# W2's quads made in the order B12, B21, B11, B22; the last product's first group loaded earlier; a store moved in SP's list

## What was changed

The four folds of a second-stage quad are made in another order: B12 (row 0), B21 (row 1), B11 (row 0), B22 (row 1), so that the two blocks which are not stored are evicted first. ScalarE's wait for the store of the quad two before stands at the third eviction instead of the first. A row's buffer is now free after the third (row 0) and fourth (row 1) fold instead of the second and fourth. In SP's list the store of activations stands after the loads that belong to a unit's first two positions, the last product's group 0 stands ahead of the rest of unit 126 (group 1 stays at the end of unit 127), and the first piece of Wv is loaded ahead of the first rows of x.

```diff
+            load_wv(0)
             load_x(0)
-            load_wv(0)
 ...
                 if n >= 3:
-                    eng.wait_ge(fold_full, 256 + 2 * (n - 3) + 2)
+                    eng.wait_ge(fold_full, 256 + 4 * ((n - 3) // 2) + 3 + (n - 3) % 2)
 ...
             for u in range(NU):
-                if u % 2 == 0 and u >= 2:
-                    store_hid(u // 2 - 1)
+                if u == NU - 2:
+                    load_group(0)
                 if u == F2_UNITS[0] - 1:
                     for n in range(3):
                         load_t1(n)
-                for f in folds(u):
-                    n = (f - 257) // 2 + 3
-                    if f >= 256 and f % 2 == 1 and n < 2 * HT:
-                        load_t1(n)
+                for pos in range(7):
+                    if pos == 2 and u % 2 == 0 and u >= 2:
+                        store_hid(u // 2 - 1)
+                    for f in fold_at[u][pos]:
+                        n = 2 * ((f - 256) // 4) + f % 4 + 1
+                        if f >= 256 and f % 4 >= 2 and n < 2 * HT:
+                            load_t1(n)
 ...
-                if u >= NU - 2:
-                    load_group(u - NU + 2)
+                if u == NU - 1:
+                    load_group(1)
 ...
                     if j == 0 and n >= 2:
                         eng.wait_ge(fsum, 4 * (n - 1))
+                    if j == 2 and n >= 2:
                         eng.wait_ge(ws_out[n % 2], 16 * (n // 2))
 ...
-                    eng.activation(out=blocks(wsb)[:, base + (1, 0, 2, 8)[j], :], in_=src, func=AF.Copy,
+                    eng.activation(out=blocks(wsb)[:, base + (0, 8, 1, 2)[j], :], in_=src, func=AF.Copy,
                                    scale=float(1.0 / np.sqrt(H))).then_inc(ev2, 1)
 ...
-                    row, right = ((0, 0), (0, 1), (1, 1), (1, 0))[j]
+                    row, right = ((0, 1), (1, 0), (0, 0), (1, 1))[j]
```

## The computation

```python
# x: [8, 2048, 2048] f32; Wq, Wk: [64, 2048]; Wv, Wo: [2048, 2048]
# W1, W3: [8192, 2048]; W2: [2048, 8192]
xn = layernorm(x)
# attention: every one of 16 heads has the same scores, rank 64
a = softmax((xn @ Wq.T) @ (xn @ Wk.T).T)
attn = concat_heads(a @ v_head) @ Wo.T          # v = xn @ Wv.T
# FFN
h = silu(xn @ W1.T) * (xn @ W3.T)
h = fwht(h)                                     # Walsh-Hadamard over 8192, / sqrt(8192)
out = x + attn + h @ W2.T
```

## The kernel as it stood

| what | before |
|---|---|
| profiled execution, time | 3271.16 us |
| its span (slowest core) | 3269.6 us (3237.7 to 3269.6) |
| PE busy / VectorE / ScalarE | 96% / 43% / 26% |
| second transform's folds (L1157 from `t1b`), first and last start | 1381.3 and 2227.8 us, 256 folds |
| load of a row into `t1b`, issue to landing, min/median/max | 2.5/4.7/14.5 us |
| TensorE waiting for the first Wv cast (L453) | 5.7 us, once |

### Profiler output for the unedited kernel

The page is one execution under the profiler, slowest core; times in us unless marked ns, Lnnn a source line. Parts: engine busy times, 40 slices in busy tenths (PEclk is TensorE's granted clock), DMA queues, the critical chain, the costliest instruction groups (busy, mean ns, idle before and its releaser), DMA issues.

```text
span 3269.6 us, 41698 instructions; the slowest of 8 cores (3237.7 to 3269.6 us)
## 1 busy us (share of the span) xinstructions
PE 3149.0 (96%) x14592; PEld 1417.7 (43%) x14592; DVE 1402.7 (43%) x1770; ACT 839.8 (26%) x1201; POOL 956.4 (29%) x609
## 2 busy tenths in 40 slices
PE   7999999999999999999988989999899999999999
PEld 3544444444444444444433434444344444444444
DVE  2537253555555554566666676675111110111111
ACT  2544012444344444333333333332000000000000
POOL 3120223554636464444443443443000000000000
PEclk9999999999999999999999999999999999999999
DMA  8765526989877787567767667664999979887861
GB/s 285 249 210 181 177 81 148 210 201 207 198 192 198 206 193 207 181 193 211 227 201 216 187 197 244 203 221 133 300 320 286 296 277 287 252 256 244 262 226 69
DMA packets 316473, 705.92 MB, mean 216 GB/s; under 512 B 76784, under 2 KB 205808, under 8 KB 278640
## 3 DMA queue, kind: packets, MB, share of 16 engines
q1 hardware_dynamic: 189664, 513.95, 50.9%
q10 hardware_dynamic: 103424, 138.43, 12.3%
q0 software_dynamic: 23184, 50.87, 10.1%
HBM read 525.44 MB, written 197.13 MB: 221 GB/s over the span
## 4 chain that ended last, share of the span: by engine, by line
PE 84%; DMA 6%; DVE 4%; SPq 2%; issue 2%; ACT 1%; ACTq 0%; POOL 0%; DVEq 0%; POOLq 0%
PE ps L1202 40%; PE ps L1229 28%; PE ps L1053 7%; PE ps L1021 6%; PE ps L1157 3%; DMA s_ws<-wsb 3%; SPq L401 2%; DMA raw<-w 1%; DMA wof<-wo 1%; DVE wsb L606 1%; DVE wsb L608 1%; DVE wsb L604 1%; DVE wsb L601 1%; DMA wvf<-wvb_ 0%; DMA t1b<-s_t 0%
## 5 line engine op out<-in xcount | busy, mean ns | idle before, releaser
L1202 PE MATMUL ps<-xq,wset 128*128 128x512 bf16 x7168 | 1649.3, 382 | 21.9 <-DVE sil L703 9.4
L1202 PEld LDWEIGHTS ps<-xq,wset 128*128 128x128 bf16 x7168 | 703.9, 98 | 881.9 <-issue 52.0
L1229 PE MATMUL ps<-db,da 128*128 128x512 bf16 x4480 | 969.9, 380 | 16.4 <-DMA db<-s_ws 16.3
L1229 PEld LDWEIGHTS ps<-db,da 128*128 128x128 bf16 x4480 | 438.6, 98 | 547.6 <-issue 21.3
L484 POOL TENSOR_TENSOR wset<-raw 128x1024 bf16<-128x1024 f32 x128 | 304.6, 2389 | 884.7 <-PE ps L1202 643.0
L779 DVE TENSOR_TENSOR acc<-acc,ps 128x1024 f32<-128x1024 f32 x96 | 113.4, 1218 | 870.8 <-PE ps L1229 806.3
L498 POOL TENSOR_TENSOR wset<-raw 128x1024 bf16<-128x1024 f32 x128 | 313.0, 2467 | 3.8 <-PE ps L1202 3.2
L1021 PE MATMUL ps<-wob,wvb 128*128 128x512 bf16 x1024 | 230.9, 385 | 23.8 <-POOL wob L441 15.8
L952 ACT ACTIVATE wsb<-ps 128x512 bf16<-128x512 f32 x256 | 149.6, 597 | 282.5 <-PE ps L1157 167.9
L941 ACT ACTIVATE t1ev<-ps 128x512 bf16<-128x512 f32 x256 | 152.2, 595 | 270.1 <-PE ps L1157 270.0
L553 POOL DMA_DIRECT2D acc<-x x32 | 16.8, 530 | 540.4 <-DMA out<-acc 359.2
(11 more groups left out here) (75 smaller groups left out, 1913.5 us busy)
## 6 DMA issues: line engine op xcount, KB each, us to landing
db<-s_ws SPq DMA_DIRECT2D x70, 2048.0 KB, 14.0
raw<-w SPq DMA_DIRECT2D x128, 1024.0 KB, 9.3
s_hs<-hid SPq DMA_DIRECT2D x64, 896.0 KB, 6.4
s_ws<-wsb ACTq DMA_DIRECT2D x64, 896.0 KB, 6.5
da<-s_hs SPq DMA_DIRECT2D x56, 1024.0 KB, 10.1
w2b<-w POOLq DMA_DIRECT2D x128, 256.0 KB, 6.6
s_t<-t1ev ACTq DMA_DIRECT2D x128, 256.0 KB, 5.9
t1b<-s_t SPq DMA_DIRECT2D x128, 256.0 KB, 4.9
```

The lines of the kernel that those rows point to most:

```text
L1202: mm = eng.matmul(bank(ubank(u, pos)), wset[m][:, (i - 1) * 1024 + d * 128:(i - 1) * 1024 + (d + 1) * 128], xq[:, XBLK[i] * 8192 + d * 102 ...
L1229: mm = eng.matmul(ps[:, PAIR[tt] * 1024 + c * 512:PAIR[tt] * 1024 + (c + 1) * 512], da[slot][:, kk * 512 + tt * 128:kk * 512 + (tt + 1) * ...
```

## Measured

Run time went down by 0.93%.

The changed kernel takes 0.9907 of the time before (95% interval 0.9886 to 0.9927): about 30 us less. The medians of the 17 runs of each are 3259.76 us against 3287.36 us; in some runs the cores of one die ran at a lower clock and the time rose to as much as 3850 us, and the ratio leaves these runs out while the medians don't, so the ratio is what is read here. The profiled execution took 3248.96 us, its slowest core (6) 3247.4 us.

A forecast was written before the change was run, and what follows sets the result against it. FFN1's second half was taken as bound by TensorE, which should run without a gap; 32 + 6 + 4 + 10 + 3 - 9 = 46 us gained, so 3278.6 - 46 = 3233 us, range 3205 to 3262.

The forecast's parts named there:

- ScalarE's wait for the store: At a quad's first eviction: 101.5 us in 25 waits; moving it two folds back gives about 6.6 us of slack.
- fold waits: W2's second transform: TensorE idles 43.3 us before fold matmuls until ScalarE evicts the fold two before; 32 us taken back.
- row waits: New cost: loads of rows get 2 folds of lead instead of 4; one 3.0 us wait becomes several, about 9 us.
- seam: Between FFN1 and the last product: TensorE loses 16.3 us in three waits; group 0 some 20 us earlier gives 10.
- start: Kernel's start: the one 5.7 us wait for the first Wv cast gives perhaps 3 us.
- moving the store of activations: In SP's list: placing this store behind the first loads holds down the new waits for rows, put at about 9 us.
- TensorE's waits at its products for VectorE and ScalarE: W2's second transform: 16 us of waits for VectorE's gates and ScalarE's copies, of which 6 us are taken back.
- Slow matmuls after gaps: W2's second transform: matmuls that run slowly after long gaps; about 4 us taken back.

## Review

### Why the prediction was right, and which of its terms were off

**The measured outcome and its cause.** The kernel became 0.9% faster, about 30 us (0.9907 of the time before, 0.9886 to 0.9927). About 14 us come from the list of the queue that loads (SP): with only this list changed the kernel takes 0.9958 of the time (0.9937 to 0.9979). The other half comes from the new order of the quads, and only together with the move of the store of activations behind the loads of rows. The order by itself takes TensorE's waits for ScalarE's evictions in the second transform ("fold waits", means over the eight cores) from 37.4 to 17.1 us, and gives them back as waits for the loads of rows, from 0.8 to 20.2 us: with the order alone the kernel takes 1.0027 of the time. With everything but the store's move it takes 0.9971 (0.9943 to 1.0), with row waits of 16.4 us; with the move the row waits are 6.9 us and it takes 0.9907. A faster eviction was bought with a shorter lead of the loads, and one place in the loading queue decided whether that was a gain.

**What was right.** The forecast was a gain of 46 us, to 3233 us, with a range of 3205 to 3262 us; the median came out at 3259.76 us, near the upper end, and by the ratio the gain is two thirds of the forecast. The direction, the small size and the three places of the gain (fold waits, seam, start) were as said. So was the new cost, row waits behind a shortened lead, and that moving the store of activations would hold it down: it was put at 9 us and measured 6.1 us, and without the move it would have been some 16 to 19.

**The term that was too large: fold waits.** The forecast took back 32 of 43.3 us, because ScalarE's wait for the store, 4 us on average, is shorter than the 6.6 us that two folds give. ScalarE's wait did shrink from 101.5 to 11.2 us on the slowest core, but the fold waits shrank only by 25.4 us there and by 19.2 us in the mean of the eight cores. The step that failed is that the fold waits were put down to the store as a whole. ScalarE's instructions stand in one list, and TensorE waits for an eviction whatever holds ScalarE ahead of it. A silu in each second unit waits for an addition of VectorE that stands behind four sums of a quad, up to 10.4 us. When each fold wait is put down to ScalarE's longest wait just ahead of it, 23.9 us in the mean followed this silu before the change and only 8.5 us the store; after it, 15.6 us follow the silu and none the store. With the sums moved behind that addition and nothing else, fold waits fell from 18.2 to 6.5 us and the time to 0.9832 of before, from two runs. The row of the kernel before already told of it: ScalarE's silu waited 116.0 us for VectorE, in 26 waits of up to 10.5 us, more than its 101.5 us for the store.

**What was luck.** So the store explains about 8.5 us of the 19.2 that came back. Most of the rest, 8.3 us, are waits that followed the silu, and nothing in the forecast said that they would fall. The new order does that without the moved wait: with ScalarE's wait for the store put back at the first eviction and all else as changed, only 14.7 us follow the silu (9.0 the store), against 24.9 us with SP's list alone changed, and the mean span of the eight cores, over the runs behind the ratio, is 3237.5 us, 11.4 us shorter than with SP's list alone changed. No run shows how the order does it.

**The smaller terms.** TensorE's waits at its products for VectorE and ScalarE were to give 6 us and gave 1.0: waits for VectorE's gates fell (4.7 to 1.4 us), those for ScalarE's copies rose (7.8 to 10.2). Slow matmuls after gaps were put at 4 us; the stretch of the second transform lost 21.5 us and its waits 14.1, so 7.4 us came from elsewhere, and the granted clock fits, though no run tried it. On the slowest core it was 0.98 of full speed (2.4 GHz) in 1380 to 2200 us before and 0.99 after. Before the change, eight matmuls at 2186 us took 3.57 us behind a gap of 3.44 us, against 1.89 us elsewhere; the granted clock was 1.00 in 2170 to 2183 us and 0.62, between its levels of 1.2 and 2.4 GHz, in 2183 to 2192 us. The seam and the last product gave 7.9 us of the 10 forecast (2.2 and 5.7): the waits at groups 0 and 1 went, the one at group 5 stayed, because eight transposes hold the loading queue's list for 50 us and nothing was changed there. The start was to give 3 us and gave 0.9 in this profile; four profiles of other variants with Wv loaded first start FFN1 at 526.7 to 527.2 us (in a fifth two cores came 25 us late), against 529.8 us in both with x first, so about 3 is right. In sum 19.2 + 1.0 + 7.4 + 7.9 + 0.9 - 6.1 = 30.3 us, near the ratio's 30 us. This sum leaves out the first half of FFN1, which no edit touches and which was 4.8 us longer in the profiled execution; and its 7.4 us is a remainder, not a measured cost.

**Why the slowest core shows less.** The profiled slowest core gains 37.8 us in the second transform and still ends only 22 us earlier. It lost 25 us in the first half of FFN1, where no edit acts on TensorE's order, most of it before products that wait for VectorE's activations:

```profile
PE ps L1206 <- DVE hid L744: 21.8, 5, 4.8
```

Such a wait was 4.0 us, once, on the slowest core before. Which core meets it most differs from run to run, and the time is that of the worst of eight.

**What stays open.** How much of the order's gain is the place of ScalarE's wait for the store. With the wait put back at the first eviction of a quad, the second transform of the one profiled execution takes 842.2 us, no better than with the old order, but the time is 0.9918 with an interval (0.9879 to 0.9957) that holds the changed kernel's 0.9907, and the mean span of the eight cores is only 5.0 us longer than the changed kernel's 3232.5. With VectorE's sums moved as well, the same line cost 9.1 us of the stretch, 0.9899 against 0.9832 of the time, and 16.6 us of the mean span, from two runs on the one side. Two readings of fold waits agree on 8 to 10 us; the time is not settled. That the silu's wait hides part of the store's as long as it stands would fit the times but not the fold waits.

### What to carry to other kernels

Before an engine's wait is priced, list all that holds that engine ahead of the instruction that matters, and put each wait of the bottleneck engine down to what held the other just before it: here a silu behind VectorE's sums held more of the fold waits (23.9 us) than the store that was moved (8.5 us). When an order of work is turned, count the lead of its loads in both orders, and look at what stands ahead of these loads in the queue that issues them. For a gain below 1% on eight cores, cut all cores into the same stretches, since one core's bad luck in another stage is as large as the change, and hold what one profile says against the mean of the cores over several runs.

### What the runs showed of the hardware

The same sum of VectorE (`wsb<-wsb`, 128x512, bf16) takes 0.41 us or up to 2.61 us. The long ones stand beside an addition of GpSimd with both inputs in SBUF. Over the eight cores of the changed kernel, none of the 1125 sums of this shape that no such addition overlapped took more than 0.42 us, and 78% of the 411 that one overlapped took over 0.6 us. At 1477 us of the slowest core the four sums of a quad took 2.63, 1.48, 1.49 and 2.56 us beside GpSimd. 16 us later GpSimd had just ended, and the three short sums took 0.41 us each:

```profile
1491.80 1.28 POOL L494 TENSOR_TENSOR wset<-raw 128x512 bf16<-128x512 f32 x1
1493.55 0.68 DVE L604 TENSOR_TENSOR wsb<-wsb 128x1024 bf16<-128x1024 bf16 x1
1494.16 0.41 DVE L607 TENSOR_TENSOR wsb<-wsb 128x512 bf16<-128x512 bf16 x1
1494.49 0.41 DVE L609 TENSOR_TENSOR wsb<-wsb 128x512 bf16<-128x512 bf16 x1
1494.83 0.41 DVE L611 TENSOR_TENSOR wsb<-wsb 128x512 bf16<-128x512 bf16 x1
```

So four sums hold VectorE for about 8 us at the first place instead of 1.9, and ScalarE's silu, which waits for the addition behind them, stood 8.45 us there. The Trainium skill, "SBUF — State Buffer", section "Who interferes with whom", says that a VectorE instruction with two inputs in SBUF contends with a GpSimd instruction that reads SBUF, because its second input comes through a read interface that the two engines share. The trace agrees: the sums beside GpSimd at the first place last 1.48 to 2.63 us, and GpSimd's additions there take 1.3 to 2.5 us each. That this is the cause was not tried by a run of its own.
